# A state-space scan on eight cores: the front loaded in three column ranges, the first B rows spread by TensorE, and the ternary blocks turned at other pairs

## The chip, the cores and the metric

The kernel runs on the 8 cores of one Trainium2 chip, in one launch. The metric is the device time of the slowest core, in microseconds (us). The cores don't talk to each other: each computes one half of the time steps of one of four batches, on its own data.

Five engines of a core work at once, each on its own queue in program order, and wait for each other by semaphores: TensorE (PE, matrix products into PSUM; PEld is its loading of weights), VectorE (DVE), ScalarE (ACT), GpSimd (POOL) and SyncE (SP), which here issues all DMA transfers.

## The reference

For each of 4 batches, `x` (512 x 512) is normalised by rows and gates a selective state-space layer over `ctx` (512 steps, 256 wide); then a feed-forward layer with ternary weights follows, each with a residual sum. Cut to what matters:

```python
xin   = einsum("ed,bld->bel", in_proj_w, ctx)             # 512 channels
u     = silu(causal_conv4(xin) + conv_b)
dt_lo, Bm, Cm = split(einsum("ke,bel->bkl", x_proj_w, u)) # 16, 16, 16 rows
delta = softplus(dt_proj_w @ dt_lo + dt_proj_b)
state = state * exp(delta * A) + (delta * u) * B          # 16 states a channel, step by step
y     = (sum(state * C) + D * u) * silu(layernorm(x))
x     = x + y
q     = ternary(w_ff)      # +1, 0, -1 by |w| > 0.7 * mean |w| of its row
x     = x + layernorm(x) @ q.T + b_ff
```

## The kernel before

A core has 256 steps of its own ("own") and the 256 before them ("early"; for the first half of a batch a mask makes them nothing). The 512 channels are four tiles (ET) of 128 partitions. The 16 states of a tile go in 8 pairs (PN = 2 states a pair) and 4 groups (two pairs a group), so there are 64 steps k, 32 pairs and 16 groups in all.

**The front.** SyncE loads `w_and_ctx` (two contraction halves with the first tile's weights and all of ctx, then the other tiles' weights), `small` (taps, biases, identity, mask and the like), `w_dt`, then `w_ff` and `gate` (the rows of x) once the weights are there. TensorE projects (`project_in`, L591) four tiles of 512 columns; between them and the next products it multiplies ones (`keep_warm`, L583). ScalarE makes the first tap of the convolution from PSUM (`tap`, L409), VectorE adds three more a tile (`add_tap`, L756), ScalarE applies silu (`silu_u`, L414). TensorE then sums `x_proj` over the four tiles (L693), ScalarE copies the result (`x_dbl`, L531), loads the table of exponential and logarithm (L532), and TensorE makes the first tile's delta product (`project_dt`, L600) from it. SyncE writes B and C of the own steps to memory and broadcasts them to all partitions (`b_rows`, `c_rows`, L300) in eight transfers.

Beside this the ternary weights are made: `absolute` on ScalarE with row sums (L486), `sign` (L490), the threshold and four products on VectorE (L895), the row means on GpSimd (L380). `turn_ternary` on TensorE (L662, L665) turns a block of 512 columns by way of PSUM, two products for each of four 128-row blocks, and `copy_ternary` on ScalarE (L494) takes it to SBUF.

**A tile's delta.** `absolute_x`, `exponent`, `logarithm` (ScalarE, L421 to L432), then on VectorE `log_max` (L769), `round_off`, `make_delta`, `make_du` (L794) and `make_reach` (L801, a sum from the right over the early steps). The first tile goes in two pieces. TensorE turns du (`turn_du`, L610), ScalarE copies it (`copy_duT`, L448) and copies the own delta (`copy_own_delta`, L442).

**The loop**, step k on each engine, written out by hand. ScalarE: `make_early_decay(k)` (L457, ring of 8) and, four steps later, `make_decay` (L471, ring of 3 pairs in PSUM). TensorE: for each pair `make_early_drive` (L627, ring of 2, may start when the sums of the pair before the last are done), and, eight pairs later, `sum_states` (L650). VectorE: `sum_early(k)` (L812) needs the early decay of k and its pair's early drive; four steps later `start_group` (L820) and one scan a pair (L833). GpSimd: `make_drive` (L326) for a group, three groups later `weight` (L340); VectorE weights groups 3, 7, 11 and 15 itself (L846). The next tile's delta is made in slots of the running tile: ScalarE's exponent at step 6 of 16, logarithm at 7, own delta at 11, copy_duT at 14; TensorE's delta product at pair 2 of 8 and the turning of du at pair 7.

**What surrounds the change in tile 0.** Ternary block 0 is turned into the bank `start` before the loop, blocks 1 to 3 one after the other into the bank `y_sum`, at pairs 0 to 5 (`PE_FIRST`), and copied by ScalarE before the loop and at steps 3, 7 and 11 (`ACT_FIRST`). `turn_ternary(k)` waits for the copy of the block that used the bank before. GpSimd multiplies `diag_b` for three of the four groups, VectorE for the last (L761).

## Time and profile before

| | us |
|---|---|
| median of 3 runs | 122.62 (122.38 to 122.79) |
| profiled execution | 123.28 |
| its span on the slowest core (core 2) | 121.5 |
| spans of the other cores | 120.1 to 121.0 |
| busy: PE, DVE, ACT, POOL | 103.2, 101.5, 85.5, 81.7 |

The rows below come from that one profiled execution, core 2. A line of the timeline has the start, the busy time, the engine, the line of the kernel, the operation, output and inputs with their shapes, the count where several were merged, and in brackets how long the engine stood idle before and what released it. Lines that share an engine are in the order of its queue.

### The profile page before, as it was taken

Reading aid. Unit: us, or ns where it says so; the run is one execution under the profiler, and the core shown is the slowest. Engines: PE = TensorE matmul, PEld = TensorE weight load, DVE = VectorE, ACT = ScalarE, POOL = GpSimd, SP = SyncE. Lnnn points to the kernel's source line nnn. Section 1 sums busy time; section 2 is a strip of 40 time slices with the busy share of each in tenths; the row PEclk is TensorE's granted clock in tenths of the full one; section 3 lists DMA queues with packets and bytes.
Section 4 is the critical chain, followed back from the end, with each engine's and each line's share of the span. In section 5 each row is a group of like instructions: output and inputs, shape, how many; then the busy total and the mean of one; then the engine's idle time right before and its main releaser. Section 6 shows DMA issues by size and latency. Waiting matters only on the chain. (4 is left out here: it accounts for less than half of the span.)

```text
span 121.5 us, 1581 instructions; the slowest of 8 cores (120.1 to 121.5 us)
## 1 busy us (share of the span) xinstructions
PE 103.2 (85%) x436; PEld 73.9 (61%) x436; DVE 101.5 (84%) x266; ACT 85.5 (70%) x200; POOL 81.7 (67%) x55
## 2 busy tenths in 40 slices
PE   6859988895999745999976999966899999999980
PEld 6424532494787534786854585844678788679630
DVE  2009981999969999849999999999999999999481
ACT  4024649995999769996985999994999897311110
POOL 0054000098391989999999999999999985773300
PEclk9999999999999995589999999999999999999999
DMA  3934890029998995000000000000000000000004
GB/s 107 178 138 102 215 354 21 11 27 128 306 140 217 391 278 149 13 0 0 5 0 0 0 3 0 0 0 3 0 3 0 5 0 0 3 0 0 0 0 173
DMA packets 3947, 9.03 MB, mean 74 GB/s; under 512 B 305, under 2 KB 1233, under 8 KB 3938
## 3 DMA queue, kind: packets, MB, share of 16 engines
q1 hardware_dynamic: 3938, 8.93, 28.5%
q8 instruction: 3, 0.05, 0.2%
q14 instruction: 6, 0.05, 0.1%
HBM read 8.37 MB, written 0.56 MB: 73 GB/s over the span
## 5 line engine op out<-in xcount | busy, mean ns | idle before, releaser
L627 PE MATMUL early_drive<-diag_b,duT 128*128 128x256 f32 x128 | 34.9, 401 | 9.0 <-DVE early_decay L812 6.9
L326 POOL TENSOR_TENSOR drive<-du,b_rows 128x1024 f32<-128x1024 f32 x16 | 37.7, 2367 | 4.8 <-DMA b_rows<-bc_scratch 4.6
L627 PEld LDWEIGHTS early_drive<-diag_b,duT 128*128 128x128 f32 x128 | 24.3, 198 | 15.5 <-DVE early_decay L812 8.2
L650 PE MATMUL y_sum<-weighted,small 128*128 128x256 f32 x128 | 32.8, 389 | 0.0
L471 ACT ACTIVATE decay<-own_delta,a_pos 128x256 f32<-128x256 f32 x64 | 29.6, 464 | 3.4 <-DVE weighted L833 2.8
L457 ACT ACTIVATE early_decay<-reach,a_pos 128x256 f32<-128x256 f32 x64 | 31.7, 497 | 0.0
L340 POOL TENSOR_TENSOR weighted<-weighted,c_rows 128x1024 f32<-128x1024 f32 (+1 forms) x13 | 28.5, 2192 | 2.9 <-DVE weighted L833 2.8
L833 DVE TENSOR_TENSOR_SCAN weighted<-decay,drive 128x512 f32<-128x512 f32 x24 | 29.2, 1217 | 0.0
L650 PEld LDWEIGHTS y_sum<-weighted,small 128*128 128x128 f32 x128 | 24.5, 195 | 5.7 <-issue 2.5
L812 DVE SCALAR_TENSOR_TENSOR early_decay<-early_decay,early_drive 128x256 f32<-128x256 f32 x64 | 25.6, 411 | 2.4 <-PE early_drive L627 2.2
L756 DVE SCALAR_TENSOR_TENSOR conv<-decay,small,conv 128x511 f32<-128x511 f32 (+2 forms) x9 | 6.6, 747 | 7.3 <-ACT conv L409 7.0
L833 DVE TENSOR_TENSOR_SCAN decay<-decay,drive 128x512 f32<-128x512 f32 x8 | 9.8, 1224 | 0.1
L380 POOL TENSOR_SCALAR neg_mean_w<-row_sum 128x4 f32<-128x4 f32 x1 | 0.2, 223 | 13.3 <-DVE abs_w L895 13.3
L812 DVE DVE_READ_ACCUMULATOR early_decay<-early_decay,early_drive 128x1 f32 x64 | 8.8, 137 | 0.0
L409 ACT ACTIVATE conv<-decay,small 128x512 f32<-128x512 f32 x3 | 2.3, 778 | 8.0 <-PE decay L591 8.0
L591 PE MATMUL decay<-w_and_ctx 128*128 128x512 f32 x12 | 6.2, 642 | 1.8 <-DMA w_and_ctx<-in_w_and_ctx 1.8
L312 POOL TENSOR_TENSOR diag_b<-masked_ident,b_turned 128x1024 f32<-128x1024 f32 x3 | 5.6, 1896 | 0.4 <-ACT b_turned L534 0.4
L442 ACT ACTIVATE own_delta<-proj 128x255 f32<-128x255 f32 x4 | 1.5, 383 | 6.0 <-DVE reach L801 5.2
L846 DVE TENSOR_TENSOR weighted<-decay,c_rows 128x512 f32<-128x512 f32 x8 | 5.6, 698 | 0.1
L591 PEld LDWEIGHTS decay<-w_and_ctx 128*128 128x128 f32 x12 | 2.2, 209 | 5.3 <-DMA w_and_ctx<-in_w_and_ctx 3.9
L376 POOL TENSOR_SCALAR masked_ident<-small 128x128 f32<-128x128 f32 x1 | 0.6, 610 | 7.1 <-DMA small<-in_small 7.1
L583 PEld LDWEIGHTS y_sum<-ones 128*128 128x128 f32 x30 | 3.7, 191 | 2.1 <-issue 2.1
(111 smaller groups left out, 146.3 us busy)
## 6 DMA issues: line engine op xcount, KB each, us to landing
b_rows<-bc_scratch SPq DMA_DIRECT2D x4, 512.0 KB, 11.1
c_rows<-bc_scratch SPq DMA_DIRECT2D x4, 512.0 KB, 15.0
w_ff<-in_w_ffn SPq DMA_DIRECT2D x1, 1024.0 KB, 8.2
gate<-in_rows SPq DMA_DIRECT2D x1, 1024.0 KB, 10.4
w_and_ctx<-in_w_and_ctx SPq DMA_DIRECT2D x2, 320.0 KB, 4.6
x1T<-in_xT SPq DMA_DIRECT2D x1, 512.0 KB, 18.1
out<-x1b SPq DMA_DIRECT2D x2, 256.0 KB, 2.0
w_and_ctx<-in_w_and_ctx SPq DMA_DIRECT2D x1, 384.0 KB, 6.3
```

Source lines behind the costliest of these rows:

```text
L312: pool.tensor_tensor(diag_b[:, g], masked_ident[:].unsqueeze(1).unsqueeze(1).broadcast_to([P, CH, GN, P]), b_turned[:, :, g * GN:(g + 1) * ...
L326: pool.tensor_tensor(drive[:, group % DRIVE_RING], du[:, et % 2, BEFORE:].unsqueeze(1).broadcast_to([P, GN, OWN]), b_rows[:, g * GN:(g + 1 ...
L340: pool.tensor_tensor(slot, slot, c_rows[:, g * GN + first:g * GN + last, :], ALU.mult).then_inc(s_pool_weighted, 1)
L457: act.activation(early_decay[:, k % EARLY_RING, :], reach[:, et % 2, :], ACT.Exp, scale=a_pos[:, et, n:n + 1]).then_inc(s_early_decay, 1)
L471: last = act.activation(decay[:, pair % DECAY_RING, half:half + OWN], own_delta[:, et % 2, :], ACT.Exp, scale=a_pos[:, et, n:n + 1])
L591: last = pe.matmul(in_banks[e], w_in[e][:, k, :], cT[:, k, :], start=(k == 0), stop=(k == KM - 1))
L627: last = pe.matmul(early_drive[:, pair % 2, c * PN * P:(c + 1) * PN * P], duT[:, et % 2, c, :], diag_b[:, g, c, j:j + PN, :].rearrange("p ...
L650: last = pe.matmul(y_sum[:, 0:OWN], ident, weighted[:, group % WEIGHTED_RING, pair % PG * PN + i, :], start=False, stop=(p == NP - 1 and i ...
L756: dve.scalar_tensor_tensor(conv[:, e, k:], in_banks[e][:, 0:L - k], taps[:, e, DC - 1 - k:DC - k], conv[:, e, k:], ALU.mult, ALU.add).then ...
L812: dve.scalar_tensor_tensor(faded, faded, 1.0, driven, ALU.mult, ALU.mult, accum_out=start[:, k:k + 1]).then_inc(s_start, 1)
L833: dve.tensor_tensor_scan(state, decay[:, pair % DECAY_RING, :], drive[:, group % DRIVE_RING, j:j + PN, :].rearrange("p n t -> p (n t)"), 0 ...
L846: dve.tensor_tensor(weighted[:, group % WEIGHTED_RING, j:j + PN, :], decay[:, pair % DECAY_RING, :].rearrange("p (n t) -> p n t", n=PN), c ...
```

## The change

- **Loads.** One array `front` holds weights, taps, ctx and the small parts, with each partition's columns side by side, and comes in three column ranges: first tile's weights, taps, biases and the early ctx (406 KB); own ctx and second tile's weights; the rest. `w_ff` is issued when the first range is there, `gate` when `w_ff` is there.
- **Convolution.** The first tile is projected, tapped and convolved in two halves of 256 columns; ctx has three more columns ahead of each half.
- **ScalarE's order.** The absolutes stand between the silus, absolute(0) ahead of silu(1); the signs are gone (GpSimd makes half signs, +0.5 or -0.5, and the ternary copies scale by 2); the table is loaded before `x_dbl` is copied; the logarithm comes before the copy plus one.
- **B rows of group 0.** TensorE spreads them over the partitions from `x_dbl` (`spread_b0`), ScalarE copies them ahead of `copy_duT`; one broadcast fewer.
- **Ternary.** Block 0 is turned before `turn_du(0)`, all blocks in `y_sum`; block 0 is copied at ScalarE's step 1, blocks 1 to 3 at 7, 11 and 15; their halves are turned at pairs 1 and 2, 3 and 4, 5 and 6.
- **VectorE.** The fourth diagonal goes to GpSimd; the last gate statistic and the aggregates go to step 3, ScalarE's seeds to step 10.
- **Warming.** Other counts of products of ones in the front; three more at the start of tiles 1 and 2.

```diff
-ROWS_ORDER = (("b", 0), ("b", 1), ("c", 0), ("b", 2), ("b", 3), ("c", 1), ("c", 2), ("c", 3))
+ROWS_ORDER = (("b", 1), ("c", 0), ("b", 2), ("b", 3), ("c", 1), ("c", 2), ("c", 3))
...
+FRONT_PARTS = {"w_in0": KM * P, "taps": ET * DC, "conv_bias": ET, "ctx0": KM * (DC - 1 + BEFORE),
+               "ctx1": KM * (DC - 1 + OWN), "w_in1": KM * P,
+               "w_in2": KM * P, "w_in3": KM * P, "w_x": ET * (DR + 2 * DS), "ident": P, "a_log": ET * DS, "mask": 1,
                "d_skip": ET}
+FRONT_LOADS = ("w_in0", "ctx1", "w_in2")
...
-WARM_UP, KEEP_WARM, WARM_TO_X_DBL = 6, 4, 7
+WARM_UP, KEEP_WARM, WARM_TO_X_DBL = 8, {"ctx1": 3, "u2": 1, "u3": 4}, 3
...
-ACT_FIRST = {"own_delta": 1, "seed": 2, "ternary": {3: 1, 7: 2, 11: 3}}
+ACT_FIRST = {"own_delta": 1, "seed": 10, "ternary": {1: 0, 7: 1, 11: 2, 15: 3}}
...
-DVE_FIRST = {"diagonal": 1}
-PE_FIRST = {"ternary": {1: (1, (2, 3)), 2: (2, (0, 1)), 3: (2, (2, 3)), 5: (3, (0, 1, 2, 3))}}
...
+DVE_FIRST = {"stats": 3}
+PE_FIRST = {"ternary": {1: (1, (0, 1)), 2: (1, (2, 3)), 3: (2, (0, 1)), 4: (2, (2, 3)), 5: (3, (0, 1)),
+                        6: (3, (2, 3))}}
+
+HALVED = 1
+TAP_ORDER = (*((e, half, k) for e in range(HALVED) for half in range(2) for k in range(1, DC)),
+             (1, 0, 1), (1, 0, 2), (1, 0, 3), (2, 0, 1), (2, 0, 2), (3, 0, 1), (2, 0, 3), (3, 0, 2), (3, 0, 3))
+KEEP_WARM_AT = {NP: 3, 2 * NP: 3}
...
-        ternary_banks = [start[:]] + [y_sum[:]] * (ET - 1)
+        ternary_banks = [y_sum[:]] * ET
+        b0_banks = [decay[:, i, :] for i in range(PG)]
...
-            sp.wait_ge(ld_w_rest, 16)
+            sp.wait_ge(ld_first, 16)
             sp.dma_start(w_ff[:], w_ffn.rearrange("(e p) i -> p e i", p=P)).then_inc(ld_ff, 16)
+            sp.wait_ge(ld_ff, 16)
             sp.dma_start(gate[:], rows.rearrange("(e p) l -> p e l", p=P)).then_inc(ld_rows, 16)
...
-            pool.wait_ge(ld_small, 16)
+            pool.wait_ge(ld_third, 16)
...
+            pool.wait_ge(ld_ff, 16)
+            for e in range(ET):
+                pool.tensor_scalar(half_sign[:, e, :], w_ff[:, e, :], 0.0, 0.5, ALU.is_ge, ALU.subtract).then_inc(s_half_sign, 1)
...
+                if group == 0:
+                    diagonal(NG - 1)
...
+                if k == 0:
+                    act.wait_ge(s_b0_copied, PG)
...
+            def copy_b0():
+                for i in range(PG):
+                    act.wait_ge(s_b0_spread, i + 1)
+                    act.activation(b_rows[:, PN * i:PN * (i + 1), :].rearrange("p n t -> p (n t)"), b0_banks[i],
+                                   ACT.Copy).then_inc(s_b0_copied, 1)
...
-            tap(0)
+            tap(0, 0)
+            tap(0, 1)
             tap(1)
             silu_u(0)
             tap(2)
+            absolute(0)
             silu_u(1)
             tap(3)
-            absolute(0)
             absolute(1)
             silu_u(2)
             absolute(2)
+            absolute(3)
             silu_u(3)
-            absolute(3)
-            for e in range(ET):
-                sign(e)
+            act.preload_act_table_set("natural_log_exp_and_others")
             act.wait_ge(s_x_proj, 1)
...
-            copy_ternary(0)
+            copy_b0()
             copy_duT(0)
...
+            def spread_b0():
+
+                for n in range(GN):
+                    last = pe.matmul(b0_banks[n // PN][:, n % PN * OWN:(n % PN + 1) * OWN],
+                                     ident[0:DS, n:n + 1].broadcast_to([DS, P]), x_dbl[0:DS, BEFORE:],
+                                     start=True, stop=True)
...
+                if pair in KEEP_WARM_AT:
+                    pe.wait_ge(s_start, PN * (pair - 1))
+                    keep_warm(early_drive[:, pair % 2, :], KEEP_WARM_AT[pair])
                 if p == 0:
                     pe.wait_ge(s_duT, et + 1)
...
-                if k > 1 and blocks[0] == 0:
+                if k > 0 and blocks[0] == 0:
                     pe.wait_ge(s_ternary_copied, k)
...
             project_dt(0)
-            pe.wait_ge(s_b_copied, 1)
+            spread_b0()
             turn_ternary(0, range(ET))
-            turn_ternary(1, (0, 1))
             turn_du(0)
...
-                if et == 0 and n == DVE_FIRST["diagonal"]:
-                    dve.wait_ge(s_b_copied, 1)
-                    dve.wait_ge(s_mask, 1)
-                    diagonal(NG - 1)
+                if et == 0 and n == DVE_FIRST["stats"]:
+                    gate_stats_of(range(ET - 1, ET))
+                    gate_moments(range(ET))
```

## Rows read from the trace of the kernel before

**Rows 1.** Chain that ended last: start us, us, what held it.
```profile
88.81 0.33 DVE y L859
...
115.34 0.23 PE y_sum L678 x2
```
**Rows 2.** Four stretches: us, busy us of each engine, granted clock, DMA share, GB/s.
```profile
40.00:45.00 5.00, 2.45 (x13) 1.78 (x13) 4.97 (x12) 3.18 (x9) 4.41 (x9) 1.00 1.03 341
45.00:48.00 3.00, 1.56 (x7) 1.13 (x6) 3.00 (x12) 3.00 (x9) 3.00 (x2) 0.64 0.65 151
51.00:54.00 3.00, 3.00 (x11) 2.49 (x11) 1.03 (x4) 3.00 (x8) 3.00 (x2) 0.72 0.00 0
60.00:70.00 10.00, 7.95 (x34) 5.70 (x34) 9.96 (x29) 8.12 (x21) 10.00 (x6) 1.00 0.00 0
```
**Rows 3.** Waits of VectorE: us in total, times, longest.
```profile
DVE drive L820 <- POOL drive L326: 1.1, 1, 1.1
...
DVE early_decay L812 <- PE early_drive L627: 2.2, 2, 2.0
```
**Rows 4.** Timeline of the front, 8 to 27 us, ScalarE and VectorE.
```profile
8.95 6.13 DVE L756 SCALAR_TENSOR_TENSOR conv<-decay,small,conv 128x511 f32<-128x511 f32 x8 [7.03 <-ACT conv L409]
...
10.51 0.78 ACT L409 ACTIVATE conv<-decay,small 128x512 f32<-128x512 f32 x1 [1.59 <-PE decay L591]
...
16.71 0.63 ACT L486 ACTIVATE abs_w<-w_ff 128x512 f32<-128x512 f32 x1 [1.75 <-DMA w_ff<-in_w_ffn]
...
19.09 0.61 ACT L414 ACTIVATE u<-conv 128x512 f32<-128x512 f32 x1
...
20.22 2.17 ACT L490 ACTIVATE sign_w<-w_ff 128x512 f32<-128x512 f32 x4
...
22.30 0.57 ACT L531 ACTIVATE x_dbl<-proj 48x512 f32<-48x512 f32 x1
22.89 1.28 ACT L532 ACT_TABLE_LOAD   x1
...
24.42 0.59 ACT L421 ACTIVATE e_abs<-proj 128x512 f32<-128x512 f32 x1
...
25.81 0.40 ACT L432 ACTIVATE ln_e<-e_abs 128x257 f32<-128x257 f32 x1
...
26.30 0.41 DVE L769 SCALAR_TENSOR_TENSOR proj<-proj,ln_e 128x257 f32<-128x257 f32 x1
```
**Rows 5.** DMA issues: count, KB each, median us from issue to landing.
```profile
w_ff<-in_w_ffn SPq DMA_DIRECT2D x1, 1024.0 KB, 8.2
...
w_and_ctx<-in_w_and_ctx SPq DMA_DIRECT2D x2, 320.0 KB, 4.6
```
**Rows 6.** Timeline, GpSimd: four products of a 128x128 tile with a column.
```profile
8.16 2.35 POOL L378 TENSOR_SCALAR diag_d<-small 128x128 f32<-128x128 f32 x4
```
**Rows 7.** Timeline of tile 0 and the start of tile 1, 33 to 59 us.
```profile
33.87 0.49 PE L662 MATMUL y_sum<-small,abs_w 128*128 128x128 f32 x2
...
34.86 1.03 PE L627 MATMUL early_drive<-diag_b,duT 128*128 128x256 f32 x4
...
37.98 0.57 ACT L494 ACTIVATE ternary<-y_sum 128x512 f32<-128x512 f32 x1
...
38.99 0.42 DVE L812 SCALAR_TENSOR_TENSOR early_decay<-early_decay,early_drive 128x256 f32<-128x256 f32 x1
...
43.54 0.38 ACT L442 ACTIVATE own_delta<-proj 128x255 f32<-128x255 f32 x1 [1.82 <-DVE reach L801]
...
45.26 0.39 DVE L812 SCALAR_TENSOR_TENSOR early_decay<-early_decay,early_drive 128x256 f32<-128x256 f32 x1
...
46.69 0.36 ACT L448 ACTIVATE duT<-proj 128x256 f32<-128x256 f32 x1
...
55.95 0.60 ACT L421 ACTIVATE e_abs<-proj 128x512 f32<-128x512 f32 x1 [1.03 <-PE proj L600]
...
58.49 0.45 DVE L812 SCALAR_TENSOR_TENSOR early_decay<-early_decay,early_drive 128x256 f32<-128x256 f32 x1
```

More of the change, by code:

```diff
@@ L88, in by_pool, with build @@
     return sum(g not in DVE_GROUPS for g in range(group))
-def build(nc, w_and_ctx_h, small_h, w_dt_h, w_ffn, rows, xT, b_ff, out):
+def build(nc, front_h, w_dt_h, w_ffn, rows, xT, b_ff, out):
     with ExitStack() as ctx:
@@ L102, in build @@
         bc_dram = nc.dram_tensor("bc_scratch", [2 * DS, OWN], F32).ap()
-        w_and_ctx = sb("w_and_ctx", [P, KM, DI + L])
-        small = sb("small", [P, SMALL])
+        front = sb("front", [P, FRONT])
         w_dt = sb("w_dt", [2 * DS + DR + 1, DI])
-        cT = w_and_ctx[:, :, P:P + L]
-        w_in = [w_and_ctx[:, :, 0:P]] + [w_and_ctx[:, :, L + e * P:L + (e + 1) * P] for e in range(1, ET)]
         def part(name):
-            first = sum(list(SMALL_PARTS.values())[:list(SMALL_PARTS).index(name)])
-            return small[:, first:first + SMALL_PARTS[name]]
+            return front[:, front_at(name):front_at(name) + FRONT_PARTS[name]]
+        cT = front[:, front_at("ctx0"):front_at("ctx0") + KM * (2 * (DC - 1) + L)].rearrange("p (h k t) -> p k h t", h=2, k=KM)
+        w_in = [part(f"w_in{e}").rearrange("p (k c) -> p k c", k=KM) for e in range(ET)]
         ident = part("ident")
@@ L221, in build @@
         s_b_copied = sem("s_b_copied")
-        s_diag_dve = sem("s_diag_dve")
+        s_b0_spread = sem("s_b0_spread")
+        s_b0_copied = sem("s_b0_copied")
         s_diag_pool = sem("s_diag_pool")
@@ L685, in _ @@
             keep_warm(proj, WARM_UP)
-            for e in range(ET):
-                project_in(e)
-            pe.wait_ge(ld_small, 16)
-            for e in range(ET):
-                if e < 2:
-                    keep_warm(y_sum, KEEP_WARM)
+            pe.wait_ge(ld_first, 16)
+            project_in(0, 0)
+            keep_warm(y_sum, KEEP_WARM["ctx1"])
+            pe.wait_ge(ld_second, 16)
+            project_in(0, 1)
+            project_in(1)
+            pe.wait_ge(ld_third, 16)
+            for e in range(2, ET):
+                project_in(e)
+            for e in range(ET):
+                keep_warm(y_sum, KEEP_WARM.get(f"u{e}", 0))
                 pe.wait_ge(s_u, e + 1)
@@ L749, in _, with add_tap @@
         def _(dve):
[L750 removed]
+            def add_tap(e, half, k):
+                first, last = (half * BEFORE, half * BEFORE + BEFORE) if e < HALVED else (0, L)
                 if k == 1:
[L753 removed]
+                    dve.wait_ge(s_tap[e], half + 1)
                 else:
[L755 to L764 removed]
+                    dve.wait_ge(s_conv[e], (DC - 1) * half + k - 1)
+                begin = max(first, k)
+                source = (half_banks[e][half][:, DC - 1 + begin - first - k:DC - 1 + last - first - k] if e < HALVED
+                          else in_banks[e][:, begin - k:last - k])
+                dve.scalar_tensor_tensor(conv[:, e, begin:last], source,
+                                         taps[:, e, DC - 1 - k:DC - k], conv[:, e, begin:last], ALU.mult,
+                                         ALU.add).then_inc(s_conv[e], 1)
             def log_max(et, piece=0):
@@ L886, in _ @@
             dve.memset(own_delta[:, :, 0:1], -FAR).then_inc(s_fill, 1)
-            for e, k in TAP_ORDER:
-                add_tap(e, k)
+            for e, half, k in TAP_ORDER:
+                add_tap(e, half, k)
             dve.wait_ge(s_abs_w, ET)
@@ L965, in _ @@
                                          ALU.add).then_inc(s_out, 1)
-_INS = ["w_and_ctx", "small", "w_dt", "w_ffn", "rows", "xT", "b_ff"]
+_INS = ["front", "w_dt", "w_ffn", "rows", "xT", "b_ff"]
 def kernel(x, ctx_1024, L0_xattn_in_proj_w, L0_xattn_conv_w, L0_xattn_conv_b, L0_xattn_x_proj_w,
@@ L989 @@
              "ident": np.eye(P, dtype=np.float32), "a_log": by_tile(L0_xattn_A_log), "d_skip": by_tile(L0_xattn_D)}
+    for e in range(ET):
+        parts[f"w_in{e}"] = by_contraction(w_inT[:, e * P:(e + 1) * P])
     w_dt = np.concatenate([np.asarray(L0_xattn_dt_proj_w).T, np.asarray(L0_xattn_dt_proj_b)[None]], axis=0)
@@ L995 @@
         before = ctx_1024[b, 0:BEFORE] if half else np.zeros((BEFORE, DM), np.float32)
-        w_and_ctx = np.concatenate([w_inT[:, 0:P], before.T, ctx_1024[b, own].T, w_inT[:, P:]], axis=1)
+        padded = np.concatenate([np.zeros((DC - 1, DM), np.float32), before, ctx_1024[b, own]])
+        parts["ctx0"], parts["ctx1"] = by_contraction(padded[:DC - 1 + BEFORE].T), by_contraction(padded[BEFORE:].T)
         parts["mask"] = np.full((P, 1), half, np.float32)
-        small = np.concatenate([parts[name] for name in SMALL_PARTS], axis=1)
+        front = np.concatenate([parts[name] for name in FRONT_PARTS], axis=1)
         rows = np.concatenate([x[b][:, others], x[b][:, own]], axis=1)
-        arrays = [w_and_ctx, small, w_dt, L0_ffn_weight, rows, x[b, own].T, L0_ffn_bias]
+        arrays = [front, w_dt, L0_ffn_weight, rows, x[b, own].T, L0_ffn_bias]
         maps.append({f"in_{n}": laid(a) for n, a in zip(_INS, arrays)})
```

93 lines of the change are left out of this document (42 added, 51 removed).

## Prediction, made before the changed kernel was run

> **What bounds the kernel now.** I read the chain of waits first. From 89.1 us, where VectorE hands over the y of tile 1 (step 46), to 115.57 it is TensorE without a pause [rows 1]. So the end stands at a fixed distance from VectorE's steps, and whatever moves the steps moves the end. Then the stretches: in 60 to 70 VectorE is busy 9.96 of 10 us and GpSimd 10.00, so each microsecond in which VectorE stood still is a microsecond of the run [rows 2]. Its waits in the loop are few: 2.2 us for TensorE's early products and 1.1 us for the first drive [rows 3]. The first belongs to the stretch where the granted clock is 0.64 (45 to 48) and 0.72 (51 to 54), that is 1.2 GHz from about 45.8 (full speed for 0.84 of the first 3 us) to 52.7 (for 1.32 of the last 3), with VectorE busy only 1.03 of the last 3 us; it fell after TensorE had been busy 2.45 of 5 us [rows 2].
>
> Below, X is the start of VectorE's first maximum (line 769), 26.30 before [rows 4], and "step k" its k-th early sum (line 812); step 23 is in tile 1. From step 23 on nothing that decides is edited, so the answer is the new time of step 23.
>
> **The front.** Removed from ScalarE's path to X: four signs ahead of x_dbl (2.17 us) and the table load behind it (1.28 us), and the first range lets the taps begin before the second arrives [rows 4]. What is late next is w_ff, because absolute(0) now stands in ScalarE's queue ahead of silu(1) and tap(3). Before, w_ff was issued at 8.46 and landed 8.2 us later [rows 5], where ScalarE already waited 1.75 us for it [rows 4]. Now it is issued when the first range is there, about 5.0: the issue lies in the first microsecond and the 320 KB parts took 4.6 us, this one has 406 KB but fewer ahead of it [rows 5]. With the same 8.2 us it lands at 13.2; bounds 11.5 (the gate rows no longer share its transfer) and 14.4 (the rest of the front does). Behind it: absolute 0.63, silu 0.61, tap 0.78 and four VectorE taps, the last of twelve, at 6.13/8 = 0.77 [rows 4]: conv ends at 13.2 + 5.0 = 18.2 (before 17.84). The half-width taps therefore buy nothing at this point, but cost nothing either. Two absolutes stand ahead of silu(3): it starts at about 18.5 and ends at 19.1 (before 19.70). The table load covers the x product, so x_dbl starts at 19.1 + 1.28 = 20.4 (before 22.30). From there: copy 0.57, the delta product about 1.2 (x_dbl ended at 22.87, e_abs was ready by 24.42 at the latest, so at most 1.55), and from the absolute's start to the logarithm's end 24.42 to 26.21, less about 0.35 for the copy that now stands behind the logarithm, 1.45 [rows 4]: X = 23.6.
> VectorE arrives at about the same time: before, from the first sign's end (20.8) to X it took 5.5 us for four ternary products, four statistics and their aggregates; one statistic and the aggregates, about 1.0, leave, so from the last absolute's end at 18.6 it is at X by 23.2 [rows 4]. The products need GpSimd's four half signs (128x512). The nearest row is 128x128 in 2.35/4 = 0.59 [rows 6]; scaled by columns no more than 2.35 each, and no less than 0.59. At 1.76, between them with a fixed part taken off, four end at 13.2 + 7.0 = 20.2, ahead of the fourth product; at 2.35 they end at 22.6 and X moves by about 1.5. I take X = 23.6, a gain of 2.7, with 1.2 to 3.4 as bounds.
> The queues that it is moved past: SyncE now waits for w_ff before it issues the gate rows, so these leave at 13.2 and, alone and at 8.2 us like w_ff [rows 5], land at 21.4, when VectorE comes to their statistics (X - 2.0 or so); no slack, and 0.5 of X at stake. The store of B and C waits for x_dbl as before and leaves 2 us earlier, with seven broadcasts behind it in place of eight. On GpSimd the half signs stand ahead of the row means and the three diagonals, which wait for VectorE's products anyway.
> On the table load: the row shows 1.28 us from x_dbl's end, and e_abs 0.25 us after it with two small operations between [rows 4]. The Trainium skill (ScalarE: Activation LUTs, What ACT_TABLE_LOAD costs) states about 2.66 us for a switch of sets, a drain included; by that, as an estimate, x_dbl and the end would be 1.4 us later than by the row. The trace disagrees; I leave that a chance of 0.02, counted with the late front.
>
> **b0 by TensorE, the diagonal, the statistics.** Eight instructions for b0 and sixteen for ternary block 0 lie on TensorE between the delta product and the turning of du, where TensorE had ternary work before; the two b0 copies (0.57 each, as for a copy of 512 columns [rows 7]) lie beside VectorE's work on du, and would delay copy_duT by 0.1 to 0.3 if VectorE were faster. What they buy is the 1.1 us of [rows 3]: the first drive no longer waits for a broadcast from memory. VectorE also loses one diagonal (to GpSimd, to a slot where that waited for b rows) and gets one statistic and four aggregates, work of like size. What is gained is eaten at step 6: pair 3's early product stands on TensorE behind ternary block 1's halves, which wait for block 0's copy at ScalarE's step 1. The order there gives about X+10.1 for step 6, as before. I count nothing for these edits up to step 6, with -0.5 to +0.5.
>
> **Ternary at pairs 1 to 6.** This is where the change costs. Before, step 8 was at 38.99 = X+12.69, step 12 at 45.26 = X+18.96, step 23 at 58.49 = X+32.19 [rows 7]. All blocks now share one bank, so the first half of a block waits for the copy of the block before it, and TensorE's queue is in order.
> At pair 3, block 2 waits for the copy at ScalarE's step 7. Before, the copy in that slot ended at 38.55 = X+12.25 [rows 7]; two small seeds leave its front, for which I take 0.4 (no row; 0 to 0.6), so X+11.8. Then half a block, 33.87 to 34.86, about 0.9, and pair 4's product, 1.03 [rows 7]: step 8 at X+13.8, 1.1 later than before (the bounds of the seeds give 0.9 to 1.5).
> At pair 5, block 3 waits for the copy at step 11, which stands behind own_delta(1), which waits for VectorE's reach. Before, own_delta came at 43.54, 4.55 after step 8 [rows 7]; so now at X+18.35. Its copy, half block and pair 6's product (0.3 + 0.57 + 0.9 + 1.03) give step 12 at X+21.2, 2.2 later than before (45.26, without a wait) [rows 7]. TensorE stands idle from X+15.5 (pair 5's end, 1.7 after step 8) to X+19.2.
> Then pair 6, the half block, pair 7 and the turning of du: copy_duT, which never waited at 46.69 = X+20.39, comes at about X+23.25 [rows 7]. From there ScalarE decides. Before, from copy_duT to step 23 it was 11.80 us, with 1.03 of waiting for the delta product (55.95) and about 0.4 of slack [rows 7]; the wait goes, block 3's copy (0.48) comes. Step 23: X+34.1, 1.9 later than before.
>
> **The clock.** The idle 3.7 us between X+15.5 and X+19.2 is longer than any in the stretch after which the level fell before. I expect 1.2 GHz from within that gap; it stayed 6.8 us before, 45.8 to 52.7 [rows 2]. If it is back at X+24, TensorE's 3.5 us of work up to the turning of du take 2.2 more (bounds 0, no fall, and 3.5, all of it slow). The three warming products at pair 8 come after that work and stand beside ScalarE's copy; at pair 16 they run in a wait. They cost nothing and come too late here.
>
> **Sum.** Step 23: 23.6 + 34.1 + 2.2 = 59.9 against 58.49, so +1.4. On the profiled run, 123.28 (its span 121.5 and 1.8 around it), that is 124.7; the median shown is 122.62, which lies 0.66 below the profiled run, so 124.0.
>
> **Rivals.**
> Clock holds. The idle gap is covered or the level comes back before pair 6. Then -2.7 + 1.9 = -0.8: 121.8; 121.1 with the best front. For it: in 60 to 70 TensorE was busy 7.95 of 10 us and the level held [rows 2]. Against: that is far denser than the 1.2 us of work in the 5 us before X+19.2. It decides if the granted clock is 1.00 from step 11 to step 16.
> The copies do not hold TensorE. If block copies come early enough that pairs 4 and 6 are in time, the loop is as long as before and the front comes through: 119.9. Against: own_delta's wait for reach was 1.82 us before [rows 7], and the copy is queued behind it.
> The front is late (the slower side). w_ff at 14.4 or half signs at 2.35 each give X near 24.9 in place of 23.6, and with the forecast's loop 125.3. It decides from w_ff landing after about 13.5. For it: ScalarE waited for w_ff before as well [rows 4]. The row of GpSimd was taken beside VectorE taps that read one operand from PSUM. The Trainium skill (GPSIMD Engine Reference, Specifications) says that GpSimd shares SBUF interfaces with VectorE and collides with instructions that have two SBUF inputs, as the ternary products have; no row here shows such a pair at once. If by that mechanism the last half sign (1.76) and a product (0.75) ran one after the other, X would be 0.75 later: 124.8 (chance 0.03, counted with the late front).
>
> **How the numbers follow.** Forecast 0.50 (123.0 to 124.9); clock holds 0.22; copies do not hold 0.09; late front 0.16; the rest 0.03. The range 120.8 to 125.4 leaves out the lowest case and the tail of the late front. About 0.3% (0.37 us) is what a measurement here can tell from no change. Below 122.25: most of the second and all of the third case, 0.29. Within 0.3%: the upper edge of the second and the lower edge of the forecast, 0.14. Above: 0.57.
>
> **What would show it.** Right: x_dbl near 20.4 and line 769 near 23.6; the ternary turns at pairs 3 and 5 released by ScalarE's ternary copies; VectorE waiting about 1 us each at steps 8 and 12 for the early product; granted clock 0.5 somewhere between 40 and 48; step 23 near 59.9. Wrong: no VectorE wait at steps 8 and 12, a clock of 1.00 throughout the hand-over to tile 1, or X before 22.9.

## The result, and the profile after

| | before | forecast | after |
|---|---|---|---|
| median, us | 122.79 (122.38 to 123.45, 5 runs) | 124.0 (120.8 to 125.4) | 126.32 (lowest 125.52) |
| ratio | | 1.011 | 1.0241 [1.0178, 1.0303] |
| profiled execution, us | 123.28 | 124.7 | 125.52 |
| its span, core 2, us | 121.5 | | 123.7 |

The change made the kernel 2.4% slower: the direction forecast, by more than twice the amount, and above the range. (One of the five runs after, 134.68 us, was disturbed: ratios leave such runs out and medians count them, and without it the median after is 125.97.)

The steps of the prediction, on core 2 of both profiles. X is the start of VectorE's first maximum, now L805; "step k" is its k-th early sum, now L848.

| | before | forecast | after |
|---|---|---|---|
| w_ff landed (us after its issue) | 16.7 (8.2) | 13.2 (8.2) | 12.4 (7.9) |
| x_dbl | 22.30 | 20.4 | 20.13 |
| X | 26.30 | 23.6 | 23.58 |
| step 8 | X+12.69 | X+13.8 | X+14.15 |
| step 12, at a full clock | X+18.96 | X+21.2 | (X+23.52, clock low) |
| duT of tile 1 | X+20.39 | X+25.45 | X+26.09 |
| step 23 | 58.49 = X+32.19 | 59.9 = X+36.3 | 60.52 = X+36.94 |

First the front, against [rows 4]. Timeline of the kernel after, core 2: start us, busy us, engine, line, operation, output and inputs with shapes, count, and in brackets the idle time before and what ended it.

```profile
12.43 7.61 POOL L395 TENSOR_SCALAR half_sign<-w_ff 128x512 f32<-128x512 f32 x4 [1.02 <-DMA w_ff<-in_w_ffn]
12.74 0.62 ACT L509 ACTIVATE abs_w<-w_ff 128x512 f32<-128x512 f32 x1
...
16.16 1.52 DVE L798 SCALAR_TENSOR_TENSOR conv<-early_drive,front,conv 128x510 f32<-128x510 f32 x2
...
18.67 1.28 ACT L554 ACT_TABLE_LOAD   x1
18.79 0.75 DVE L934 SCALAR_TENSOR_TENSOR abs_w<-abs_w,threshold,half_sign 128x512 f32<-128x512 f32 x1
...
20.13 0.59 ACT L557 ACTIVATE x_dbl<-proj 48x512 f32<-48x512 f32 x1 [0.18 <-PE proj L732]
...
20.81 0.75 DVE L934 SCALAR_TENSOR_TENSOR abs_w<-abs_w,threshold,half_sign 128x512 f32<-128x512 f32 x1
...
23.58 0.43 DVE L805 SCALAR_TENSOR_TENSOR proj<-proj,ln_e 128x257 f32<-128x257 f32 x1 [0.23 <-ACT ln_e L452]
```

The last taps end at 17.68 (forecast 18.2), the table load ends at 19.95, x_dbl follows at 20.13 and waits only for the x product, and VectorE comes to X 0.23 us ahead of the logarithm. The half signs take 7.61/4 = 1.90 each (estimated 1.76), end at 20.04 and hold nobody. The front is as drawn: 2.72 us earlier on core 2. Over the eight cores X was 24.93 to 26.30 before, 25.63 in the mean, and is 22.94 to 23.58 after, 23.23 in the mean: 2.4 us earlier, and core 2 happens to be the latest of the eight both times.

Then tile 0, against [rows 7], same view.

```profile
34.98 0.57 ACT L520 ACTIVATE ternary<-y_sum 128x512 f32<-128x512 f32 x1
35.60 0.49 PE L696 MATMUL y_sum<-front,abs_w 128*128 128x128 f32 x2 [1.71 <-ACT ternary L520]
36.60 1.03 PE L661 MATMUL early_drive<-diag_b,duT 128*128 128x256 f32 x4
37.73 0.42 DVE L848 SCALAR_TENSOR_TENSOR early_decay<-early_decay,early_drive 128x256 f32<-128x256 f32 x1 [1.20 <-PE early_drive L661]
42.28 0.38 ACT L463 ACTIVATE own_delta<-proj 128x255 f32<-128x255 f32 x1 [3.15 <-DVE reach L837]
42.56 0.59 ACT L520 ACTIVATE ternary<-y_sum 128x512 f32<-128x512 f32 x1
43.21 0.80 PE L696 MATMUL y_sum<-front,abs_w 128*128 128x128 f32 x2 [3.83 <-ACT ternary L520]
45.08 1.91 PE L661 MATMUL early_drive<-diag_b,duT 128*128 128x256 f32 x4
47.10 0.42 DVE L848 SCALAR_TENSOR_TENSOR early_decay<-early_decay,early_drive 128x256 f32<-128x256 f32 x1 [3.01 <-PE early_drive L661]
49.67 0.38 ACT L469 ACTIVATE duT<-proj 128x256 f32<-128x256 f32 x1 [4.17 <-PE proj L644]
60.52 0.42 DVE L848 SCALAR_TENSOR_TENSOR early_decay<-early_decay,early_drive 128x256 f32<-128x256 f32 x1 [1.08 <-ACT early_decay L478]
```

Read it downwards, each line releasing the next. ScalarE's copy at step 7 ends at 35.55; TensorE, at the head of whose queue the next half block stands, starts 0.05 later; pair 4's product comes behind the half block, and VectorE has waited 1.20 us for it at step 8. The same once more at 42.28: own_delta waits for reach, the copy waits for own_delta, the half block for the copy, pair 6's product for the half block, and VectorE stands for 3.01 us at step 12. Each product lasts about twice as long now (1.91 for 1.03). That is the clock.

Windows of the kernel after, as [rows 2] (us, then busy us of PE, PEld, DVE, ACT and POOL, granted clock, DMA share, GB/s), and VectorE's waits, as [rows 3]:

```profile
38.00:42.00 4.00, 1.38 (x9) 0.93 (x7) 3.97 (x10) 1.10 (x4) 3.13 (x7) 0.93 0.82 144
42.00:48.00 6.00, 4.79 (x18) 4.43 (x19) 2.99 (x12) 3.21 (x8) 6.00 (x4) 0.50 0.13 43
48.00:51.00 3.00, 3.00 (x20) 2.63 (x18) 2.08 (x6) 1.33 (x4) 3.00 (x2) 0.95 0.00 0
...
60.00:70.00 10.00, 8.15 (x31) 6.09 (x30) 9.45 (x25) 8.46 (x22) 6.91 (x4) 0.83 0.00 0
```

```profile
DVE early_decay L848 <- PE early_drive L661: 5.7, 4, 3.0
DVE early_decay L848 <- ACT early_decay L478: 2.2, 3, 1.1
```

The end still stands nearly at its distance from the steps: chain that ended last, against [rows 1].

```profile
105.88 0.34 DVE y_sum L895
...
117.55 0.23 PE y_sum L712 x2
```

The last entry of TensorE is 2.21 us later than before, with step 23 2.03 later; but TensorE is on the chain only behind VectorE's 105.88 now, with VectorE and ScalarE ahead of it, where it was from 89.1 before. From step 46 to step 63 VectorE needs 17.98 us for 17.79.

VectorE's waits for early products grew from 2.2 to 5.7 us; the 1.1 us for the first drive is gone. The last line of the windows holds something that the prediction did not have: the clock is down a second time within 60 to 70, where it was 1.00 before [rows 2]. And the loss of clock differs between cores (span and mean granted clock of each, kernel after):

```profile
core 2: 123.7 us, clock 0.957
...
core 4: 122.2 us, clock 0.981
core 5: 123.7 us, clock 0.957
core 6: 122.4 us, clock 0.982
```

Read in slices of 2 us, cores 2 and 5 had the low clock for about 6.8 us between 40 and 50, the other six for about 3.4: step 23 is at X+36.9 on the two, at X+36.0 to X+36.3 on the six.

### The profile page after: what moved, and what is told of

Same layout as the page of the kernel before. It is cut to its first block and busy times, and to the rows that moved or that the text cites. A ratio compares the mean times of both kernels' runs of the same rounds, so it can differ in the third digit from the quotient of the medians.

```text
span 123.7 us, 1625 instructions; the slowest of 8 cores (122.2 to 123.7 us)
## 1 busy us (share of the span) xinstructions
PE 106.5 (86%) x456; PEld 79.2 (64%) x456; DVE 101.8 (82%) x268; ACT 84.9 (69%) x199; POOL 91.1 (74%) x60
## 5 line engine op out<-in xcount | busy, mean ns | idle before, releaser
L684 PE MATMUL y_sum<-weighted,front 128*128 128x256 f32 x128 | 32.8, 389 | 0.0
L848 DVE SCALAR_TENSOR_TENSOR early_decay<-early_decay,early_drive 128x256 f32<-128x256 f32 x64 | 25.8, 413 | 8.3 <-PE early_drive L661 5.7
L684 PEld LDWEIGHTS y_sum<-weighted,front 128*128 128x128 f32 x128 | 24.5, 195 | 5.7 <-issue 2.5
L696 PE MATMUL y_sum<-front,abs_w 128*128 128x128 f32 x32 | 7.7, 329 | 6.0 <-ACT ternary L520 6.0
L696 PEld LDWEIGHTS y_sum<-front,abs_w 128*128 128x128 f32 x32 | 6.0, 225 | 8.5 <-ACT ternary L520 7.2
L798 DVE SCALAR_TENSOR_TENSOR conv<-decay,front,conv 128x511 f32<-128x511 f32 (+5 forms) x9 | 5.8, 658 | 6.0 <-ACT conv L430 5.8
L848 DVE DVE_READ_ACCUMULATOR early_decay<-early_decay,early_drive 128x1 f32 x64 | 9.0, 140 | 0.0
L395 POOL TENSOR_SCALAR half_sign<-w_ff 128x512 f32<-128x512 f32 x4 | 7.6, 1927 | 1.0 <-DMA w_ff<-in_w_ffn 1.0
L324 POOL TENSOR_TENSOR diag_b<-masked_ident,b_turned 128x1024 f32<-128x1024 f32 x4 | 7.5, 1894 | 0.0
L699 PE MATMUL y_sum<-front,neg_mean_w 128*128 128x128 f32 x32 | 7.0, 306 | 0.0
L430 ACT ACTIVATE conv<-decay,front 128x512 f32<-128x512 f32 (+1 forms) x3 | 2.1, 706 | 6.3 <-PE decay L617 6.3
L699 PEld LDWEIGHTS y_sum<-front,neg_mean_w 128*128 128x128 f32 x32 | 5.8, 226 | 0.0
## 6 DMA issues: line engine op xcount, KB each, us to landing
c_rows<-bc_scratch SPq DMA_DIRECT2D x4, 512.0 KB, 13.8
```

Source lines behind the costliest of these rows:

```text
L324: pool.tensor_tensor(diag_b[:, g], masked_ident[:].unsqueeze(1).unsqueeze(1).broadcast_to([P, CH, GN, P]), b_turned[:, :, g * GN:(g + 1) * ...
L395: pool.tensor_scalar(half_sign[:, e, :], w_ff[:, e, :], 0.0, 0.5, ALU.is_ge, ALU.subtract).then_inc(s_half_sign, 1)
L684: last = pe.matmul(y_sum[:, 0:OWN], ident, weighted[:, group % WEIGHTED_RING, pair % PG * PN + i, :], start=False, stop=(p == NP - 1 and i ...
L696: pe.matmul(turned, abs_w[:, e, k * P:(k + 1) * P], ident, start=True, stop=False)
L699: last = pe.matmul(turned, neg_mean_w[:, e:e + 1].broadcast_to([P, P]), ident, start=False, stop=True)
L848: dve.scalar_tensor_tensor(faded, faded, 1.0, driven, ALU.mult, ALU.mult, accum_out=start[:, k:k + 1]).then_inc(s_start, 1)
```

## Theories

**A.** The front gains what was forecast. TensorE's in-order queue, held at pairs 3 and 5 by ScalarE's copies, costs VectorE about 2 us; the idle time that this makes costs TensorE's clock, and that costs 2 to 3 us more on the slowest core. **Rivals:** B, the other moves cost (b0 copies ahead of duT, statistics, warming); C, the clock is hidden and the order is all; D, the clock is all and the order nothing; E and F, the warming at tiles 1 and 2 hurts or saves; and the second loss of clock matters, or is hidden.

## Experiments

Ratios are to the kernel before on the same chip, with 95% intervals. Step times in the text are from each run's timeline.

**1. The changed kernel, ternary schedule of before.**
```diff
-ACT_FIRST = {..., "ternary": {1: 0, 7: 1, 11: 2, 15: 3}}
+ACT_FIRST = {..., "ternary": {3: 1, 7: 2, 11: 3}}
-PE_FIRST = {"ternary": {1: (1, (0, 1)), 2: (1, (2, 3)), 3: (2, (0, 1)), 4: (2, (2, 3)), 5: (3, (0, 1)), 6: (3, (2, 3))}}
+PE_FIRST = {"ternary": {1: (1, (2, 3)), 2: (2, (0, 1)), 3: (2, (2, 3)), 5: (3, (0, 1, 2, 3))}}
-        ternary_banks = [y_sum[:]] * ET
+        ternary_banks = [start[:]] + [y_sum[:]] * (ET - 1)
...
             copy_b0()
+            copy_ternary(0)
             copy_duT(0)
...
-                if k > 0 and blocks[0] == 0:
+                if k > 1 and blocks[0] == 0:
...
+            pe.wait_ge(s_b_copied, 1)
             turn_ternary(0, range(ET))
+            turn_ternary(1, (0, 1))
             turn_du(0)
```


> The changed kernel with the ternary schedule of before: block 0 in the bank start and copied ahead of duT, blocks 1 to 3 copied at ScalarE's steps 3, 7, 11, their halves turned at pairs 0 to 5. Theory A (TensorE's queue held at pairs 3 and 5 by ScalarE's ternary copies, and TensorE's clock lost in the idle time, cost all that the front gains and more): X near 23.6, no VectorE wait at steps 8 and 12, step 23 near X+32.2 = 55.8, about 120 us. Rival B (the loss comes from the other moves: b0 copies ahead of duT, the statistics at step 3, the warming at tiles 1 and 2, with the ternary waits harmless): stays at 125 to 126.5.


Measured: 120.94 us, 0.9807 [0.9744, 0.987]. X 23.28 to 23.72. On core 2, which kept its clock, step 23 stands at 54.40 = X+31.12. So the rest of the change is worth 2.4 us, and rival B falls. (The 55.8 that was expected on the slowest core came out as 56.19, on core 3. It lost its clock in the front, 1.35 us by step 0, and again at 42 to 48; that second loss cost nothing, since from step 0 to step 23 it needs 26.61 us as core 2 does.) The other moves are not quite free in the loop: step 23 of core 2 is 0.3 later than the X+30.8 of the kernel before at a full clock (run 11), and 0.34 of it stands at step 0 already, X+4.50 for X+4.16, with the b0 copies and block 0's copy both ahead of copy_duT.

**2. The kernel before, new ternary schedule alone** (the same lines the other way round).

> The kernel before with the new ternary schedule alone (one bank, block 0 copied at ScalarE's step 1, blocks 1 to 3 at 7, 11, 15, halves turned at pairs 1 to 6). Theory A: X as before (26.3), VectorE waits about 1 us at step 8 and 2 to 3 us at step 12 for the early product, step 23 later by 2 to 4.7 us, 125 to 127.5 us. Rival B: within 0.5 us of the kernel before, 122.3 to 123.3.


Measured: 129.26 us, 1.0398 [1.0276, 1.0519]. By the ratio it is 4.9 us slower, a little more than the 2.2 to 4.7 that the expected times come to; the median is above their 127.5. Steps 8, 12 and 23 on the slowest core: X+14.82, X+24.18, X+37.99. The two halves of the change make 0.9807 x 1.0398 = 1.020 together, against 1.024 and 1.022 measured for the whole (here and in 5): they add up.

**3. The clock without the order:** TensorE kept busy in its two waits.
```diff
+WARM_WAIT = {3: 7, 5: 12}
...
                 if et == 0 and p in PE_FIRST["ternary"]:
+                    if p in WARM_WAIT:
+                        pe.wait_ge(s_start, PN * p)
+                        keep_warm(early_drive[:, (p + 1) % 2, :], WARM_WAIT[p])
                     turn_ternary(*PE_FIRST["ternary"][p])
```


> The changed kernel with products of ones in TensorE's two long waits (7 at pair 3, 12 at pair 5, 0.22 us each), into the bank that the next pair overwrites; the queue order stays. Theory A with the clock as half of the loss: granted clock stays 1.00 from 34 to 48, step 12 comes at X+21.3 in place of X+23.5, duT at X+23.4 in place of X+26.1, about 123.5 us. Rival C (the clock costs nothing here, the queue order is all): 125.5 to 126.5, step 12 again near X+23.5 at a full clock.


Measured: 123.47 us, 1.0047 [1.0004, 1.009]. Windows of core 2:

```profile
38.00:42.00 4.00, 3.33 (x26) 2.88 (x26) 3.97 (x10) 0.93 (x3) 3.33 (x7) 1.00 0.82 243
42.00:48.00 6.00, 5.79 (x42) 5.30 (x41) 4.39 (x15) 4.19 (x11) 6.00 (x4) 1.00 0.35 112
```

With the clock at 1.00 on every core in this stretch, step 8 is at X+14.15 as in the changed kernel, step 12 at X+21.75, step 23 at X+34.50. Products that compute nothing take 1.7 to 1.9% off the time of the changed kernel, 2.1 to 2.4 us. Rival C falls: the clock is worth 36.94 - 34.50 = 2.44 us at step 23 of core 2. What stays, 34.5 against X+31.1 in run 1, 3.4 us, is the order.

**4. The order without its wait:** early products ahead of the blocks.
```diff
-... 3: (2, (0, 1)), 4: (2, (2, 3)), 5: (3, (0, 1)), 6: (3, (2, 3))}}
+... 4: (2, (0, 1, 2, 3)), 6: (3, (0, 1, 2, 3))}}
```


> The changed kernel with blocks 2 and 3 turned whole behind the early products of pairs 4 and 6 rather than halved ahead of them (at pairs 3 and 4, 5 and 6); copies where they were. Theory A: the VectorE waits at steps 8 and 12 go; step 23 near X+32.5 to X+33, 120 to 121 us, with TensorE still idle for some us and its clock low for a part of 40 to 52. Rival D (TensorE's idle time and its clock, not the order, make the loss): the granted clock still falls before step 12 and the time stays above 123.


Measured: 122.62 us, 0.9968 [0.9931, 1.0005], between the two expectations. The waits at steps 8 and 12 are gone (X+12.86, X+19.12), but the wait has moved on. Timeline of core 2:

```profile
40.88 0.38 ACT L462 ACTIVATE own_delta<-proj 128x255 f32<-128x255 f32 x1 [1.85 <-DVE reach L836]
41.16 0.59 ACT L519 ACTIVATE ternary<-y_sum 128x512 f32<-128x512 f32 x1
41.80 0.80 PE L695 MATMUL y_sum<-front,abs_w 128*128 128x128 f32 x2 [1.97 <-ACT ternary L519]
...
46.41 0.42 DVE L847 SCALAR_TENSOR_TENSOR early_decay<-early_decay,early_drive 128x256 f32<-128x256 f32 x1 [1.85 <-PE early_drive L660]
46.55 0.38 ACT L468 ACTIVATE duT<-proj 128x256 f32<-128x256 f32 x1 [2.46 <-PE proj L643]
```

Block 3 still waits for the copy behind own_delta, and now pair 7 and the turning of du stand behind the whole block. Step 23 is at X+32.34 on cores 3 and 4, whose clock held up to there, and at X+33.7 to X+34.0 on the five that lost it at 40 to 46. Against run 3 this order gives 34.50 - 32.34 = 2.16 us of the 3.4, and the clock still takes 1.4 to 1.6 where it falls: both cost time, and rival D falls too.

**5. The changed kernel once more,** and **6. without the warming at tiles 1 and 2** (`KEEP_WARM_AT = {}`).

> The changed kernel once more, on the chip of the experiments. If the gap between its profiled execution (125.52) and its median (126.32) comes from which cores lose the clock at which product, this profile shows again cores that differ by 1 to 2 us at step 12 to 16 with equal waits, and the time is 125.5 to 126.7. If it was one odd execution, 124.5 to 125.

> The changed kernel without the products of ones at the start of tiles 1 and 2. Theory A (the second loss of clock, at 62 to 70 us, and the warming beside it cost next to nothing, since VectorE's steps 23 to 46 keep their distance): within 0.6 us of the changed kernel, 125.5 to 126.7. Rival E (the warming products delay pairs 8 and 16, and cause the late steps): faster by 1 us or more. Rival F (they keep the clock): slower by 1 us or more.


Measured: 125.72 us, 1.0217 [1.0162, 1.0272], and 125.84, 1.0232 [1.0175, 1.029]. The two differ by less than their intervals, so the three products at each tile's start neither cost nor save 1 us, and rivals E and F fall. Run 6 gave more than it was made for, since three of its eight cores kept their clock. The same program in one execution, core 6 and then core 3, 42 to 48 us:

```profile
42.00:48.00 6.00, 4.44 (x28) 3.92 (x29) 4.39 (x15) 4.10 (x11) 6.00 (x4) 1.00 0.19 57
...
42.00:48.00 6.00, 3.77 (x13) 3.41 (x14) 3.12 (x8) 3.22 (x8) 6.00 (x3) 0.55 0.27 74
```

On both TensorE waited 3.82 us for the copy of step 11. The early product behind it, and VectorE's step 12, on core 6 and then core 3:

```profile
44.08 1.03 PE L661 MATMUL early_drive<-diag_b,duT 128*128 128x256 f32 x4
45.22 0.42 DVE L848 SCALAR_TENSOR_TENSOR early_decay<-early_decay,early_drive 128x256 f32<-128x256 f32 x1 [1.25 <-PE early_drive L661]
...
46.10 1.91 PE L661 MATMUL early_drive<-diag_b,duT 128*128 128x256 f32 x4
48.12 0.42 DVE L848 SCALAR_TENSOR_TENSOR early_decay<-early_decay,early_drive 128x256 f32<-128x256 f32 x1 [3.01 <-PE early_drive L661]
```

Step 23 is at X+34.5 on cores 0, 6 and 7, and at X+36.16, 36.92, 36.99, 37.27 and 37.38 on the others: one wait, and a price from 0 to 2.9 us. Read in slices of 2 us, core 2, at X+36.16, had the low clock for about 3.4 us, the other four for about 6.8. The spans are 121.3 and 123.4 to 124.8. The 124.8 is core 3, whose X is 24.62 where the others have 23.39 to 24.02: the slowest core is late by its front as well as by its clock. In the three other executions of this run other cores keep a mean clock of 1.00 (core 5 in two, cores 0 and 5 in one), so it is not a fixed core that decides.

**7. and 8. The old schedule, its gap filled:** run 1 with block 3 in two halves around pair 6's product and seven products of ones between; then also more warming in the front.
```diff
-PE_FIRST = {"ternary": {..., 5: (3, (0, 1, 2, 3))}}
+PE_FIRST = {"ternary": {..., 5: (3, (0, 1)), 6: (3, (2, 3))}}
+FILL = 7
...
                     turn_ternary(*PE_FIRST["ternary"][p])
+                    if p == 5:
+                        keep_warm(y_sum[:, 3 * P:], FILL)
```
```diff
-WARM_UP, KEEP_WARM, WARM_TO_X_DBL = 8, {"ctx1": 3, "u2": 1, "u3": 4}, 3
+WARM_UP, KEEP_WARM, WARM_TO_X_DBL = 8, {"ctx1": 3, "u2": 5, "u3": 4}, 3
```


> The changed kernel with the ternary schedule of before, and TensorE's idle time ahead of tile 1 filled: block 3 turned half at pair 5, half behind pair 6, and seven products of ones between them. Theory A: granted clock 1.00 from 34 to 52 on every core, step 23 near X+31.1 on all (as on the cores that kept their clock with the old schedule), 119.5 to 120.3 us. Rival G (the drop follows from something else than the idle time): the clock falls again on half of the cores, 120.9.

> The same with four more products of ones ahead of the third x product (five instead of one), where TensorE stands idle for 1.2 to 1.3 us in the front. Theory A: the loss of clock at 22 to 28 us, seen on one to two cores of each run and worth 1.35 us at step 0 there, goes; the slowest core has X+31.1 at step 23; 119 to 119.8 us. If the products delay the x products: X later by 0.3 to 0.5 us, and 120 or more.


Measured: 121.19 us, 0.9825 [0.9761, 0.9888], and 120.87, 0.9786 [0.9731, 0.984], no different from run 1 within the intervals and both above what theory A expected. In both profiles the clock is 1.00 from 34 to 52 on all cores, so rival G falls, and step 23 is at X+31.1, as theory A has it, but for run 7's core 0: it lost its clock at 22 to 28 (step 0 at X+5.86 instead of X+4.5) and alone sets the time. Run 8's profiled execution shows no such core (119.79); three others have one or two with a mean clock of 0.983 to 0.985, and take 120.8 to 120.9. One slow core is enough. What makes the clock fall in the front on some cores stays open.

**9. One number:** copy of block 2 ahead of own_delta.
```diff
-ACT_FIRST = {..., "ternary": {1: 0, 7: 1, 11: 2, 15: 3}}
+ACT_FIRST = {..., "ternary": {1: 0, 7: 1, 10: 2, 15: 3}}
```


> The changed kernel with one number changed: block 2's copy at ScalarE's step 10 in place of 11, so ahead of own_delta, which waits for VectorE's reach. Theory A (the 3 us wait at step 12 is that copy queued behind own_delta): step 8 stays at X+14.15, step 12 comes without a wait near X+20.4, TensorE's idle time before pair 6 shrinks from 3.8 us to under 1; step 23 at X+32.4 to X+32.6 where the clock holds and about 1.3 later where it falls; 121.4 to 122.6 us. Rival H (pair 6 is late for another reason, its block's products or its own release): step 12 stays beyond X+21.5 and the time at 123.5 or more.


Measured: 121.32 us, 0.9859 [0.9812, 0.9906]. Timeline of core 2:

```profile
38.56 0.60 ACT L520 ACTIVATE ternary<-y_sum 128x512 f32<-128x512 f32 x1 [0.19 <-PE y_sum L699]
...
40.20 1.04 PE L661 MATMUL early_drive<-diag_b,duT 128*128 128x256 f32 x4
...
42.29 0.38 ACT L463 ACTIVATE own_delta<-proj 128x255 f32<-128x255 f32 x1 [2.36 <-DVE reach L837]
...
44.01 0.39 DVE L848 SCALAR_TENSOR_TENSOR early_decay<-early_decay,early_drive 128x256 f32<-128x256 f32 x1
```

The copy now stands in the time in which ScalarE waited for reach anyway, pair 6's product starts at 40.20 instead of 45.08, and step 12 comes without a wait at X+20.42. Step 23 is at X+32.2, and the clock stays at 1.00 from 34 to 58 on all eight cores. One slot in ScalarE's order turns the change from 2.2 to 2.4% slower into 1.4% faster. Rival H falls.

**10. All waits gone:** early products first, copies at 1, 6, 10, 15, and the warming of run 8.
```diff
-ACT_FIRST = {..., "ternary": {1: 0, 7: 1, 11: 2, 15: 3}}
+ACT_FIRST = {..., "ternary": {1: 0, 6: 1, 10: 2, 15: 3}}
-PE_FIRST = {... 3: (2, (0, 1)), 4: (2, (2, 3)), 5: (3, (0, 1)), 6: (3, (2, 3))}}
+PE_FIRST = {... 4: (2, (0, 1, 2, 3)), 5: (3, (0, 1)), 6: (3, (2, 3))}}
```


> The changed kernel with copies of blocks 1 and 2 at ScalarE's steps 6 and 10, block 2 turned whole behind pair 4's early product, block 3's halves behind those of pairs 5 and 6, and five products of ones in place of one ahead of the third x product. Theory A: no VectorE wait for an early product beyond that of step 6, TensorE never idle for over 1.5 us from 34 to 48; step 8 at X+12.9, step 12 at X+19.1, step 23 at X+30.8 to X+31.3; 119.8 to 121 us, level with or better than the old schedule with the gap filled (120.87). Rival I (block 0's copy and the b0 copies inside the loop cost what the old order pays ahead of it): step 23 at X+32 or later, above 121.3.


Measured: 120.20 us, 0.9772 [0.9726, 0.9819]. Steps 8, 12 and 23 at X+12.86, X+19.12 and X+30.9: rival I falls. But two of the eight cores, 1 and 3, lost the clock at 60 to 68 for longer than core 2 of the changed kernel did at 64 to 70. Windows of core 1, then core 2, which kept it:

```profile
60.00:64.00 4.00, 3.39 (x10) 2.23 (x9) 4.00 (x14) 2.54 (x7) 4.00 (x3) 0.58 0.00 0
64.00:68.00 4.00, 4.00 (x16) 3.46 (x15) 3.02 (x8) 3.42 (x10) 4.00 (x3) 0.56 0.01 2
...
60.00:64.00 4.00, 2.98 (x15) 2.27 (x14) 4.00 (x13) 2.81 (x8) 4.00 (x3) 1.00 0.00 0
64.00:68.00 4.00, 4.00 (x22) 3.40 (x22) 4.00 (x13) 4.00 (x11) 4.00 (x3) 1.00 0.01 2
```

From step 23 to step 32 core 1 needs 13.82 us and core 2 12.38: 1.44 us, and the span 119.6 instead of 117.8. Core 4 of run 9, the slowest there, shows the same 13.83 us, with its clock low from 60 to 70.

**11. The kernel before, its gap filled** as in 7, for what the clock costs there.

> The kernel before with TensorE's idle time ahead of tile 1 filled in the same way (block 3 in two halves at pairs 5 and 6, seven products of ones between). Theory A (the kernel before pays for its clock as well, 0 to 1.35 us at step 23, most on the slowest core): granted clock 1.00 from 34 to 54, 121.6 to 122.4 us against 123.1. Rival J (the low clock of the kernel before is hidden): 122.8 to 123.4.


Measured: 122.60 us, 0.9944 [0.9911, 0.9977], between the two expectations. Two of eight cores still lost some clock at 46 to 52; the others have step 23 at X+30.7 to X+30.8, against X+31.14 to X+32.45 in the profile before. So the kernel before pays up to 1.6 us a core for its clock as well, and rival J falls, but only part of it is won back here.

**12. Run 10 with the second gap filled.**
```diff
+FILL_AT = {13: 6, 14: 3}
...
                 for summed in SUMS_AT.get(...):
                     sum_states(summed)
+                for _ in range(FILL_AT.get(pair, 0)):
+                    pe.matmul(late_y[:, 0:P], ones[:, 0:P], ones[:, 0:P], start=False, stop=False)
```


> The kernel with early products first and copies at steps 1, 6, 10 and 15 (120.20), with products of ones in TensorE's two waits for VectorE ahead of tile 2 (six behind pair 13's sums, three behind pair 14's, into the unused half of y_sum). Theory A (the clock lost at 60 to 68 us costs 1.5 us where it stays low for 6.6 us, as on two cores there, and little where it stays low for 3.4): granted clock 1.00 from 34 to 74 on every core, steps 23 to 32 in 12.4 us on all, 119.5 to 120.0 us. Rival K (it is hidden behind VectorE): 120.0 to 120.5 as before, whatever the clock. If the products are in the way of pair 14 or of the sums: slower than 120.5.


Measured: 119.54 us (119.37 to 119.92), 0.9721 [0.9664, 0.9778], faster than both kernels. Cores of the profiled execution, slowest and fastest:

```profile
core 1: 117.5 us, clock 1.000
core 2: 117.3 us, clock 1.000
```

All eight have step 23 at X+30.9 and step 32 12.4 us later, and the eight spans lie within 0.2 us; X itself differs by 0.3. The intervals of runs 10 and 12 overlap; what run 10's core 1 lost is shown by its steps, and no core of run 12's profile loses the clock there, so rival K falls where the loss is long.

## Why the prediction was right, and where it was wrong

**The front** was right to 0.02 us at X, though by parts that offset each other: w_ff landed 0.8 earlier than taken, x_dbl came 0.27 earlier, and from there to X it took 0.25 longer. The half signs took 1.90 and not 1.76. The gate rows landed 5.2 us after their issue, not 8.2, so the 0.5 us put at stake there never was. That the sum meets X so closely is partly luck: it goes from core 2 to core 2, and the mean gain over the cores is 2.4, not 2.72. The late-front rival (X near 24.9) did not occur on any core of this profile.

The table load took 1.28 us as in the row, from 18.67 to 19.95, and x_dbl started at 20.13, of which 0.18 is waiting for TensorE. The Trainium skill (ScalarE: Activation LUTs, What ACT_TABLE_LOAD costs) gives about 2.66 us for a switch of sets, a drain included; by that, as an estimate, x_dbl would have started near 21.3. The trace disagrees. Two of the products that VectorE made ran wholly or partly beside GpSimd's half signs; the first of these two and the last product, which ran alone, both show 0.75 us, so the 0.75 us that the prediction put at stake for a collision did not appear. The Trainium skill (GPSIMD Engine Reference, Specifications) says that GpSimd and VectorE share SBUF interfaces and contend when VectorE has two SBUF inputs; these rows show no sign of it.

**The queue** was right in kind and place, and about 0.4 short in size: 1.9 us later at step 23 was forecast, and it was 2.3. "Step 8 at X+13.8" was X+14.15, "step 12 at X+21.2" is X+21.75 at a full clock, step 23 X+34.5 instead of X+34.1 (runs 3 and 6). 0.17 of that is the copy at step 7, which ended at X+11.97 and not at X+11.8; the rest lies in the way from a copy to VectorE's step (own_delta to step 12 took 3.06 us on core 6 of run 6, 2.8 in the sum). Run 9 shows the cause of the larger wait as it was put: the copy behind own_delta.

**The clock** was right in its cause and mis-sized. On core 2 it fell within the idle gap, as said, and step 23 of that core moved by 2.44 against the 2.2 forecast. But 2.2 was worked out for one core, and the metric takes the slowest of eight. Run 6 shows what those eight draw from one and the same gap: 0, 1.7, and 2.4 to 2.9. The bound of 3.5 was written down, and then not carried into the range of the forecast, which ended at 124.9.

**The sum** is the step that failed: the queue (1.9, measured 2.3) and the clock (2.2, measured 2.44 on core 2) were sized too small, a step down by 0.66 was taken that the runs don't show, and the stretch behind step 46 was put at nothing. Of the 2.3 us between 124.0 and 126.32, 0.66 is the step from the profiled run down to a median of three. The prediction gave no reason for it but the three runs themselves. Two later runs of the kernel before took 123.45 and 123.37, and on the chips of the experiments its median is 123.1 to 123.5, so its profiled run was not above the usual; without this term the forecast would have been 124.7 and the range would have ended near 126.1. 0.62 is step 23 (queue 0.4, clock 0.24, X -0.02). 0.2 comes behind step 46, where the prediction had put nothing; run 1 shows it too (47.84 us from step 23 to step 63, 47.66 before) and run 2 does not (47.63), so it belongs to the other moves and not to the ternary schedule. The last 0.80 is the median after above its own profiled run. 0.35 of that is the one run of 134.68, without which the median is 125.97, and run 5 has 125.72, so most of the 0.8 is chance. The slowest cores of three other executions took 123.8, 124.5 and 124.9 us, with clocks of 0.957 to 0.959, against 123.7 in the profile. How much of that spread is clock and how much a late X, as on core 3 of run 6, stays open.

**What the prediction missed whole** is the second loss of clock at 62 to 70. In the changed kernel's profile it costs nothing: from step 23 to step 40 core 2 needs 21.74 us before and after. Runs 9 and 10 show that it can cost 1.4 to 1.5 us on a core when it lasts.

**The rivals.** "Clock holds" is run 3: forecast 0.8 below the kernel before, measured 0.25 below it by the profiles (123.03 against 123.28) and 0.4 above it by the medians. 0.4 of the 0.55 by which the profiles miss the forecast is the queue's again. "The copies do not hold TensorE" (119.9) is run 10, 120.20, and with the second gap filled run 12, 119.54; run 9, 121.32, takes away only the second wait.
